# New engine orders and PSUM places for a decoder layer on eight cores, with the products of ones moved

**Profiler page.** One profiled execution on the slowest core, in us unless ns is written; L12 is line 12 of the kernel. 1 busy time (PEld: TensorE's weight loads), 2 busy tenths in 40 slices (PEclk: granted clock), 3 DMA queues, 4 the chain that ended last, 5 costly groups with the idle time before them and its releaser, 6 DMA issues.

```text
span 115.7 us, 3728 instructions; the slowest of 8 cores (114.2 to 115.7 us)
## 1 busy us (share of the span) xinstructions
PE 103.5 (89%) x1460; PEld 81.2 (70%) x1460; DVE 82.3 (71%) x207; ACT 75.5 (65%) x133; POOL 36.1 (31%) x45
## 2 busy tenths in 40 slices
PE   0999997998997999999999999899979999999920
PEld 0989775686765867776566757656858799899910
DVE  5003779557334569888799999699698778777981
ACT  4007353577877999996996788466589895785000
POOL 8955103223451121045980042000401220420740
PEclk9999999999999999999999999999999999999997
DMA  2997469557449426950150033000000000000022
GB/s 74 178 219 251 146 151 220 172 129 249 160 121 308 161 53 156 309 184 19 51 181 21 8 128 119 10 0 6 2 6 0 6 0 6 3 3 6 3 71 71
DMA packets 9556, 11.45 MB, mean 99 GB/s; under 512 B 3170, under 2 KB 7746, under 8 KB 9282
## 3 DMA queue, kind: packets, MB, share of 16 engines
q1 hardware_dynamic: 9538, 11.20, 33.8%
HBM read 6.63 MB, written 0.41 MB: 61 GB/s over the span
## 4 chain that ended last, share of the span: by engine, by line
PE 64%; ACT 12%; DVE 10%; issue 5%; POOL 3%; DMA 2%; SPq 1%; POOLq 1%; ACTq 0%; DVEq 0%
PE psum L903 35%; PE psum L1030 9%; PE psum L1014 4%; PE psum L979 4%; ACT w_raw L607 3%; PE psum L1059 3%; PE psum L1143 3%; PE psum L1054 2%; ACT v_c L528 2%; DVE nmax_s L704 2%; DMA qst_c<-qx_parts 2%; ACT kx L506 2%; PE psum L913 2%; DVE nmax_c L710 2%; ACT prob L540 1%
## 5 line engine op out<-in xcount | busy, mean ns | idle before, releaser
L540 ACT ACTIVATE prob<-psum 128x800 f32<-128x800 f32 (+2 forms) x32 | 25.6, 837 | 7.1 <-PE psum L1014 5.7
L710 DVE TENSOR_REDUCE nmax_c<-psum 100x2 f32<-100x722 f32 x32 | 27.7, 902 | 3.0 <-PE psum L979 2.6
L1030 PE MATMUL psum<-prob,v_c 128*32 128x100 f32 (+1 forms) x384 | 12.0, 253 | 0.2 <-issue 0.2
L443 POOL TENSOR_TENSOR power_cross<-mv_cross,exponents 100x2 f32<-100x2 f32 x4 | 3.9, 985 | 25.0 <-DVE mv_cross L787 25.0
L422 POOL TENSOR_TENSOR ctx_parts<-ctx_sb,ctx_parts 128x722 f16<-128x722 f32 x4 | 6.2, 1558 | 15.6 <-ACT ctx_parts L501 15.6
L979 PE MATMUL psum<-kst_c,qst_c 64*100 64x361 f16 x64 | 10.0, 338 | 0.9 <-DMA qst_c<-qx_parts 0.4
L1030 PEld LDWEIGHTS psum<-prob,v_c 128*32 128x32 f32 (+1 forms) x384 | 8.0, 109 | 2.7 <-issue 2.0
L704 DVE TENSOR_REDUCE nmax_s<-psum 100x8 f32<-100x800 f32 x8 | 7.5, 986 | 2.2 <-PE psum L970 2.1
L1014 PE MATMUL psum<-qst_c,kst_c 64*128 64x100 f16 (+1 forms) x192 | 8.0, 209 | 0.8 <-issue 0.7
L903 PE MATMUL psum<-wv_c_parts,ctx_parts 128*128 128x256 f16 (+1 forms) x72 | 8.5, 273 | 0.2 <-issue 0.2
L501 ACT ACTIVATE ctx_parts<-ctx_sb 128x722 f16<-128x722 f32 x4 | 3.2, 805 | 8.0 <-DMA ctx_sb<-in_ctxT 8.0
(11 more groups left out here) (135 smaller groups left out, 225.4 us busy)
## 6 DMA issues: line engine op xcount, KB each, us to landing
kst_c<-kx_parts SPq DMA_DIRECT2D x12, 180.5 KB
ctx_sb<-in_ctxT SPq DMA_DIRECT2D x4, 361.0 KB, 5.4
w_raw<-in_w_up SPq DMA_DIRECT2D x1, 1024.0 KB, 6.8
w_raw<-in_w_down SPq DMA_DIRECT2D x1, 1024.0 KB, 7.1
arena<-q_parts SPq DMA_DIRECT2D x6, 100.0 KB, 2.8
arena<-k_parts SPq DMA_DIRECT2D x6, 100.0 KB, 2.5
qst_c<-qx_parts SPq DMA_DIRECT2D x12, 50.0 KB, 1.9
xT_sb<-in_xT SPq DMA_DIRECT2D x2, 200.0 KB, 5.5
```

What stands on the lines that cost most here:

```text
L443: pool.tensor_tensor(power[kind][:, b, 0:n], mv[kind][:, b, 3 - n:3], exponents[:, first:first + n], ALU.pow)\
L540: act.activation(prob[of_prob[0]][0:keys, :, :], pair(f"{step}_scores", b, u)[0:keys, :, 0:QUAD * TOK], ACT.Exp)\
L710: dve.tensor_reduce(nmax_c[b][:, :, j], pair("cross_max", b, j)[0:TOK, :, 0:CTX], AX.X, ALU.max, negate=True)\
L1030: last = pe.matmul(attn[rows, quad, 0:TOK], v_of(8 * half + 2 * quad + e), probs[0:keys, e, m * TOK:(m + 1) * TOK], start=first and m < HA ...
```

**Old kernel.**

| | before |
|---|---|
| median of 3 executions (lowest to highest), us | 118.26 (117.71 to 118.38) |
| the profiled execution's own time, us | 117.51 |
| its span on the slowest core (all cores), us | 115.7 (114.2 to 115.7) |
| busy: TensorE matmul / weight load, us | 103.5 / 81.2 |
| busy: VectorE / ScalarE / GpSimd, us | 82.3 / 75.5 / 36.1 |
| TensorE's share of the chain that ended last | 64% |
| granted TensorE clock, median of each die | 0.990 and 0.995 |

**Computes.**

```python
# x: (32, 100, 256), ctx: (32, 361, 256); 16 heads of 16; weights 256x256, FFN 256 -> 1024 -> 256
def attention(q_in, kv_in, Wq, bq, Wk, bk, Wv, bv, Wo, bo):       # the self attention has no biases
    q, k, v = heads(q_in @ Wq.T + bq), heads(kv_in @ Wk.T + bk), heads(kv_in @ Wv.T + bv)
    attn = softmax(where(mask, q @ k.T / sqrt(16), -1e8))          # the mask stands in the cross attention only
    return merge(attn @ v) @ Wo.T + bo

def ternary_linear(x, w):
    w_t = sign(w) * (abs(w) > 0.5 * mean(abs(w)))
    return (x / (rms(x) + 1e-8)) @ w_t.T

x = layernorm(x + attention(x, x, ...))
x = layernorm(x + attention(x, ctx, ...))
x = layernorm(x + ternary_linear(gelu(ternary_linear(x, w_up)), w_down))
```

**Modification.**

`ones_set`, which sets the tile of ones, becomes VectorE's first step, ahead of `qset_s`, which zeroes half of the arena. `WARM_UP` goes from 7 to 10 products. The three products ahead of `self_max.3.1` are gone, and two now stand ahead of `q_self.0`. TensorE projects the keys of the first two batches before their queries. `down.1` comes ahead of `up.3`. Beyond that the orders of all five engines, the PSUM banks and the buffers of the exponentials are new throughout; VectorE for instance sets two of the cross attention's query rows (`qset.2`, `qset.0`) in the head, and the DMA queue loads xT0 first. The functions that the tables call are unchanged.

```diff
--- before.py
+++ after.py
...
-WARM_UP = 7
-FILL = {("self_max", 3, 1): 3, ("self_scores", 0, 0): 4, ("cross_scores", 0, 0): 2}
+WARM_UP = 10
+FILL = {("q_self", 0, 0): 2, ("self_scores", 0, 0): 4, ("cross_scores", 0, 0): 2}
...
-q_self.0:2 k_self.0:0 q_self.1:4 k_self.1:5 v_ctx.0:01 v_self.0:3 self_max.0.1:01 self_max.1.1:23 self_max.1.0:45
+k_self.0:0 q_self.0:3 q_self.1:4 k_self.1:5 v_ctx.0:01 v_self.0:2 self_max.0.1:01 self_max.1.1:23 self_max.1.0:45
 self_max.0.0:01 any_keys.0:7 k_ctx.0:23 self_max_row.0:0 k_ctx.1:45 self_max.3.1:23 self_max.2.1:01 self_scores.0.0:23
-self_max.3.0:45 self_scores.0.1:01 self_max.2.0:23 self_values.0.0 self_values.0.1 self_scores.1.0:45
...
-up.3.0:1 up.3.1:2 down.1:5 gram.2:1 down.2:3 gram.3:5 down.3:2
+self_scores.0.1:45 self_max.3.0:01 self_max.2.0:23 self_values.0.0 self_values.0.1 self_scores.1.0:45
+self_scores.1.1:01 self_max_row.1:7 self_turn.0:3 v_self.1:2 self_norm_turn.0:0 self_values.1.0 self_values.1.1
+self_out.0:7 self_scores.2.0:23 self_scores.2.1:45 self_turn.1:7 self_scores.3.0:01 self_values.2.0 self_norm_turn.1:3
+self_values.2.1 x1_turn.0:7 self_scores.3.1:23 self_turn.2:5 q_cross.0:4 self_norm_turn.2:7 self_out.1:0 k_ctx.2:23
...
+cross_out.2:3 ffn_in.1:4 up.0.1:2 cross_turn.3:5 up.0.0:3 up.1.1:2 cross_norm_turn.3:4 up.1.0:1 cross_out.3:4 gram.0:5
+ffn_in.2:3 down.0:1 up.2.0:3 up.2.1:5 gram.1:2 ffn_in.3:0 down.1:4 up.3.1:2 up.3.0:3 gram.2:1 down.2:4 gram.3:2
+down.3:5
...
-ctx_hi.0 q_hi.0 k_hi.0 w_hi.wv_c k_hi.1 q_hi.1 vc_copy.0 w_hi.wk_c v_copy.0 ctx_hi.1 kx_hi.0 kx_32.0 kx_hi.1 kx_32.1
...
+k_hi.0 ctx_hi.0 q_hi.0 w_hi.wv_c k_hi.1 q_hi.1 vc_copy.0 w_hi.wk_c v_copy.0 ctx_hi.1 kx_hi.0 kx_32.0 kx_hi.1 kx_32.1
...
-qset_s.0 ones_set.0 q_lo.0 vs_ones.0 k_lo.0 w_lo.wv_c q_lo.1 spare.0 mask_prep.0 k_lo.1 w_lo.wk_c smax_red.0.1
...
+ones_set.0 qset_s.0 spare.0 k_lo.0 vs_ones.0 q_lo.0 w_lo.wv_c mask_prep.0 qset.2 q_lo.1 diag_set.0 k_lo.1 qset.0
+w_lo.wk_c smax_red.0.1 smax_red.1.1 smax_red.1.0 smax_red.0.0 query_table.0 srow_hi.0 srow_lo.0 smax_red.3.1
+smax_red.2.1 smax_red.3.0 smax_red.2.0 srow_hi.1 srow_lo.1 self_recip.0 self_o_norm.0 self_resid.0 self_stats.0
...
-stack_ones.2 stack_ones.3 stack_ones.1 vc_ones.2 vc_ones.0 stack_ones.0 ctx_lo.0 init_ident.0 ctx_lo.1 kx_lo.1
...
+vc_ones.0 stack_ones.0 init_ident.0 vc_ones.2 stack_ones.1 ctx_lo.0 vc_ones.1 ctx_lo.1 stack_ones.3 stack_ones.2
...
-load.wq_s load.xT0 load.wk_s load.mask load.ctx0 load.xT1 load.wv_c load.wk_c load.wv_s q_stack.0.0 k_stack.0.1
-q_stack.0.2 k_stack.0.2 q_stack.0.1 k_stack.0.0 load.ctx1 load.bk q_stack.1.1 k_stack.1.0 load.ctx2 load.bq load.bv
...
+load.xT0 load.wk_s load.wq_s load.mask load.ctx0 load.xT1 load.wv_c load.wv_s load.wk_c q_stack.0.1 q_stack.0.0
+k_stack.0.2 q_stack.0.2 k_stack.0.0 k_stack.0.1 load.ctx1 load.bv load.bk k_stack.1.1 load.wo_s q_stack.1.2 load.bq
+q_stack.1.1 q_stack.1.0 k_stack.1.0 k_stack.1.2 mask_dma.0 load.ctx2 srow_dma.0.0 srow_dma.0.1 load.wq_c k_cstack.1.0
```

More of the change, by code:

```diff
@@ L58 @@
[L58 to L77, removed]
@@ L78 @@
-ffn_in.0:5 cross_values.3.4 cross_values.3.5 cross_out.2:1 ffn_in.1:7 cross_turn.3:0 up.0.0:4 up.0.1:1
-cross_norm_turn.3:5 up.1.1:0 cross_out.3:4 up.1.0:2 gram.0:1 ffn_in.2:3 down.0:5 up.2.0:2 ffn_in.3:1 up.2.1:4 gram.1:0
-up.3.0:1 up.3.1:2 down.1:5 gram.2:1 down.2:3 gram.3:5 down.3:2
+self_scores.0.1:45 self_max.3.0:01 self_max.2.0:23 self_values.0.0 self_values.0.1 self_scores.1.0:45
+self_scores.1.1:01 self_max_row.1:7 self_turn.0:3 v_self.1:2 self_norm_turn.0:0 self_values.1.0 self_values.1.1
@@ new lines @@
+self_out.0:7 self_scores.2.0:23 self_scores.2.1:45 self_turn.1:7 self_scores.3.0:01 self_values.2.0 self_norm_turn.1:3
+self_values.2.1 x1_turn.0:7 self_scores.3.1:23 self_turn.2:5 q_cross.0:4 self_norm_turn.2:7 self_out.1:0 k_ctx.2:23
+self_out.2:1 x1_turn.1:4 self_values.3.0 self_values.3.1 cross_max.0.1:01 cross_max.0.7:45 q_cross.1:7 self_turn.3:1
+cross_max.0.4:23 v_ctx.1:45 cross_max.0.5:01 self_norm_turn.3:3 x1_turn.2:2 cross_max.0.3:45 cross_max.0.2:01
+q_cross.2:2 self_out.3:7 cross_max.0.6:45 cross_max.0.0:23 v_ctx.2:01 cross_max.1.3:23 cross_max_row.0:7
@@ new lines @@
+cross_max.1.0:45 k_ctx.3:01 cross_max.1.2:45 w_sum.0:7 cross_max.1.5:23 cross_scores.0.0:45 w_sum.1:7 cross_max.1.1:01
+cross_scores.0.1:23 cross_max.1.7:45 cross_values.0.0 cross_max.1.6:23 cross_scores.0.2:01 cross_max.1.4:45
+cross_values.0.1 cross_scores.0.3:23 cross_max.2.7:01 cross_values.0.2 cross_max_row.1:7 cross_max.2.0:45
+cross_scores.0.4:23 cross_max.2.1:01 cross_values.0.3 x1_turn.3:7 cross_scores.0.5:23 cross_max.2.4:01 q_cross.3:7
+cross_max.2.5:45 cross_max.2.6:23 cross_scores.1.0:01 cross_values.0.4 cross_values.0.5 cross_max.2.2:45
@@ new lines @@
+cross_scores.1.1:01 cross_max.2.3:23 cross_turn.0:7 cross_scores.1.2:45 cross_values.1.0 cross_scores.1.3:01
+cross_scores.1.4:23 cross_max_row.2:5 cross_values.1.1 cross_values.1.2 cross_max.3.0:01 cross_max.3.4:45
+cross_scores.1.5:23 cross_norm_turn.0:7 cross_values.1.3 cross_max.3.7:01 cross_values.1.4 cross_values.1.5
+cross_max.3.6:45 cross_max.3.5:23 cross_scores.2.0:01 cross_out.0:7 cross_scores.2.1:23 cross_max.3.1:01
+cross_values.2.0 cross_scores.2.2:45 cross_max.3.3:23 cross_scores.2.3:01 cross_values.2.1 cross_max.3.2:45
@@ new lines @@
+cross_values.2.2 cross_scores.2.4:23 cross_scores.2.5:01 cross_values.2.3 cross_max_row.3:4 cross_turn.1:7 v_ctx.3:01
+cross_norm_turn.1:2 cross_values.2.4 cross_values.2.5 cross_scores.3.0:23 cross_scores.3.1:45 cross_scores.3.2:01
+cross_out.1:7 cross_scores.3.3:23 cross_values.3.0 cross_values.3.1 cross_turn.2:7 cross_scores.3.4:45
+cross_scores.3.5:01 cross_values.3.2 cross_values.3.3 cross_norm_turn.2:4 ffn_in.0:5 cross_values.3.4 cross_values.3.5
+cross_out.2:3 ffn_in.1:4 up.0.1:2 cross_turn.3:5 up.0.0:3 up.1.1:2 cross_norm_turn.3:4 up.1.0:1 cross_out.3:4 gram.0:5
@@ L81 @@
+ffn_in.2:3 down.0:1 up.2.0:3 up.2.1:5 gram.1:2 ffn_in.3:0 down.1:4 up.3.1:2 up.3.0:3 gram.2:1 down.2:4 gram.3:2
+down.3:5
 """
 ACT_TABLE = """
-ctx_hi.0 q_hi.0 k_hi.0 w_hi.wv_c k_hi.1 q_hi.1 vc_copy.0 w_hi.wk_c v_copy.0 ctx_hi.1 kx_hi.0 kx_32.0 kx_hi.1 kx_32.1
-self_exp.0.0:0 self_exp.0.1:4 self_attn_copy.0 self_exp.1.0:0 ctx_hi.2 self_exp.1.1:2 self_oT.0 self_attn_copy.1
-v_copy.1 self_exp.2.0:1 self_exp.2.1:2 self_norm.0 self_attn_copy.2 self_oT.1 x1T_copy.0 self_exp.3.0:0 self_exp.3.1:3
-qx_32.0 qx_hi.0 self_oT.2 wsign.0 self_norm.1 kx_hi.2 x1T_copy.1 self_attn_copy.3 kx_32.2 wabs.0 qx_32.1 self_norm.2
@@ L87 @@
[L87 to L91, removed]
@@ L92 @@
-cross_exp.3.4:3 cross_exp.3.5:2 xnT_hi.0 xn_scale.1 cross_attn_copy.3 gelu_table.0 xnT_hi.1 gelu.0.0 h_hi.0.0 gelu.0.1
-h_hi.0.1 xn_scale.2 gelu.1.0 xnT_hi.2 gelu.1.1 h_hi.1.0 h_hi.1.1 xn_scale.3 gelu.2.0 xnT_hi.3 h_hi.2.0 gelu.2.1
-h_hi.2.1 gelu.3.0 gelu.3.1 h_hi.3.1 h_hi.3.0
+k_hi.0 ctx_hi.0 q_hi.0 w_hi.wv_c k_hi.1 q_hi.1 vc_copy.0 w_hi.wk_c v_copy.0 ctx_hi.1 kx_hi.0 kx_32.0 kx_hi.1 kx_32.1
+self_exp.0.0:2 self_exp.0.1:4 self_attn_copy.0 ctx_hi.2 self_exp.1.1:4 self_exp.1.0:1 v_copy.1 self_oT.0
@@ new lines @@
+self_attn_copy.1 self_exp.2.0:2 self_exp.2.1:1 self_norm.0 self_oT.1 self_attn_copy.2 x1T_copy.0 self_exp.3.0:3
+self_exp.3.1:0 qx_32.0 qx_hi.0 self_oT.2 wsign.0 self_norm.1 kx_hi.2 x1T_copy.1 kx_32.2 self_attn_copy.3 wabs.0
+qx_32.1 self_norm.2 vc_copy.1 x1T_copy.2 self_oT.3 qx_hi.1 qx_32.2 ctx_hi.3 wsign.1 vc_copy.2 qx_hi.2 wabs.1 kx_hi.3
+kx_32.3 cross_exp.0.0:3 cross_exp.0.1:1 self_norm.3 cross_exp.0.2:0 cross_exp.0.3:2 cross_exp.0.4:1 x1T_copy.3
+cross_exp.0.5:0 qx_32.3 qx_hi.3 cross_exp.1.0:3 cross_attn_copy.0 cross_exp.1.1:4 cross_exp.1.2:2 cross_exp.1.3:1
@@ new lines @@
+cross_exp.1.4:0 cross_exp.1.5:3 cross_attn_copy.1 cross_exp.2.0:3 cross_exp.2.1:0 cross_exp.2.2:4 cross_exp.2.3:2
+cross_exp.2.5:4 cross_exp.2.4:2 vc_copy.3 xn_scale.0 cross_attn_copy.2 cross_exp.3.0:0 cross_exp.3.1:2 cross_exp.3.2:4
+cross_exp.3.3:1 cross_exp.3.4:0 cross_exp.3.5:2 xn_scale.1 xnT_hi.0 cross_attn_copy.3 gelu_table.0 xnT_hi.1 gelu.0.1
+h_hi.0.1 gelu.0.0 h_hi.0.0 gelu.1.1 h_hi.1.1 gelu.1.0 xn_scale.2 xnT_hi.2 h_hi.1.0 gelu.2.0 xn_scale.3 xnT_hi.3
+h_hi.2.0 gelu.2.1 h_hi.2.1 gelu.3.1 gelu.3.0 h_hi.3.0 h_hi.3.1
@@ L102 @@
-self_shift.2 qset.3 self_recip.3 cmax_red.0.4 self_o_norm.3 qset.2 cmax_red.0.5 cmax_red.0.2 cmax_red.0.3 self_resid.3
-cmax_red.0.6 self_stats.3 self_aggr.3 cmax_red.0.0 crow_hi.0 crow_lo.0 cmax_red.1.3 cmax_red.1.0 self_veps.3
-cmax_red.1.2 self_shift.3 w_thr.0 cmax_red.1.5 w_thr.1 cmax_red.1.1 cmax_red.1.7 cmax_red.1.6 cmax_red.1.4
-cmax_red.2.7 crow_hi.1 crow_lo.1 cmax_red.2.1 cmax_red.2.0 cmax_red.2.4 cmax_red.2.5 cmax_red.2.6 cmax_red.2.2
-cmax_red.2.3 tern.1.2 cross_recip.0 cross_o_norm.0 crow_hi.2 crow_lo.2 cmax_red.3.0 cmax_red.3.4 cmax_red.3.7
@@ new lines @@
+w_lo.wk_c smax_red.0.1 smax_red.1.1 smax_red.1.0 smax_red.0.0 query_table.0 srow_hi.0 srow_lo.0 smax_red.3.1
+smax_red.2.1 smax_red.3.0 smax_red.2.0 srow_hi.1 srow_lo.1 self_recip.0 self_o_norm.0 self_resid.0 self_stats.0
```

(41 more changed lines are left out.)

**Effect.** Change in run time: +2.0%.

The changed kernel is slower. Its time relative to the kernel before is 1.0196, with a 95% interval of 1.0139 to 1.0253: 118.15 us before (median of 6 executions), some 120.5 us after.

The account below looks back on a forecast made before the run. The prediction took TensorE to bound the kernel almost everywhere. Its terms, -0.7 + 0.5 - 0.5 - 0.2, summed to -0.9 us, of which it kept 0.7: 117.6 us from 118.26, range 116.3 to 119.2.

Parts of the forecast that it names:

- TensorE bounds the middle, so little is to be had there: Middle: TensorE computes 24.04 of 25.00 us, so new orders and PSUM places recover at most the last few tenths, or lose some.
- the first projection gets quick: minus 0.7: Head: with TensorE busy 1.3 us earlier, a good part of 1.2 us of slow running in the first projection goes, minus 0.7 us.
- Two products in the head: plus 0.5: Head: the two added products are four more passes at the quick rate of 0.83/6 us, plus 0.5 us.
- Three products removed: minus 0.5: Ahead of the third batch's self maxima: 0.83 us of products go, part may return as waiting for stacked rows, minus 0.5 us.
- Reordering in the middle: minus 0.2, by estimate: Middle of the kernel: the new orders were put at a gain of 0.2 us, by estimate.
- The other side, at 119.2 us: Middle: TensorE waits for PSUM banks or DMAs, some 0.3 us in several places; removed products become waits; chance of slower 0.22.

**Why the prediction was wrong.**

It forecast 117.6 us and a faster kernel, with 119.2 as the upper end; the kernel took some 120.5 us, 2% more than before.

**The main cause.** The new orders delay TensorE in two places ahead of 45 us, and the two together are the loss. First, the score rows of the self attention (row maxima sent back by DMA, without which no self scores can start) come late: the first self scores start 9.5 us behind the first self maxima instead of 8.8, because a 256 KB load and a 361 KB load were put ahead of small copies in the DMA queue and because VectorE makes the rows behind a step that waits for a late bias. Second, with three swapped pairs of steps (two on TensorE, one on VectorE) on the way through the self attention's output the stretch up to the first cross maxima takes 18.9 us instead of 18.1 (18.6 on most cores). With both undone in the changed kernel the two stretches were 8.7 and 18.0 us, and the time was 117.6 us, no slower than before; all PSUM places, the products of ones and the other engines' orders stayed as changed, while the whole DMA order behind the head went back.

How the loss divides between the two is open. With only the rows made late in the kernel before, the ratio was 1.0085. With only the DMA order and the bias step undone in the changed kernel it was 1.0112 instead of 1.0196, and that kernel lost some 0.5 us at the head, since its first loads no longer fitted. With the swaps alone undone, rows still late, the kernel took 118.9 us; its cores at a granted clock of 0.98 or more were 0.7 us longer than those of the kernel before beside it, where the changed kernel's average 116.9 us against some 115 before. By the same measure the changed kernel with only the rows moved early was 0.3 us longer than the kernel before beside it (13 readings in three executions). In these readings, which come from different chips, moving the rows early took back 1.6 of some 1.9 us and undoing the swaps 1.2, so the two do not simply add up. A part that belongs to neither alone is the half-clock slice told below. Which of the three swaps matters most was not tried one by one.

Point by point:

- *TensorE bounds the middle, so little is to be had there.* Right: 24.26 of 25 us busy after, 24.04 before, and the part behind 45 us changed by 0.3 us only, to the good. Ahead of 45 us the new orders lost 1.6 us in the mean over the cores.
- *The warm-up starts near 1.4 us and ends near 6.2; nothing starts earlier, but the first projection gets quick: minus 0.7.* The mechanism is right: warm-up from 1.05 to 5.50 us, first projection at 5.97 us, and it took 1.62 us instead of 2.74. The Trainium skill (TensorE: Matmul & The Clock Gate, What's actually happening) says that the array's default state is the throttled one and that activity releases it. The trace agrees, with 2.74 us for eight matmuls right behind a late warm-up and 1.62 behind an early one (only the durations show it: the granted clock reads 1.00 in both heads). As a term of the sum it measured zero: with the new products of ones alone in the kernel before the ratio was 0.9993 (0.9949 to 1.0037), because the next projection waits for the second half of x, 0.46 us there and 0.73 in the changed kernel. The prediction named loads as a floor, and still kept the gain.
- *Two products in the head: plus 0.5.* They took 0.61 us, ahead of a projection behind which TensorE waits 0.73 us for x anyway. The same ratio covers them: zero.
- *Three products removed: minus 0.5.* Zero, by the same ratio. Their 0.83 us became 0.73 us of waiting for row copies. They had stood in a wait, so the line before which they stood should have been read as a line that waits.
- *Reordering in the middle: minus 0.2, by estimate.* **This is the step that failed.** It covered all the new orders with one guess of a gain, and those orders cost some 2.3 us (120.5 against 118.15, with the products of ones at zero). The SP and VectorE tables were in the diff: `load.wo_s` and `load.ctx2` ahead of the score rows, `query_table` ahead of `srow_hi`. The kernel before keeps TensorE busy with four products of ones right ahead of the first self scores, and the scores follow them without a wait, so a delay of the rows had to land on TensorE.
- *The other side, at 119.2 us:* it named the right kind, a DMA that today just arrives and removed products that turn into waits, at too small a price. The slowest core adds to it. In the profiled execution core 2 had, behind its waits of 1.25, 1.30 and 0.55 us, some 3 us at half clock:

```profile
PE   6897989855999998999998998999999999999920
...
PEclk9999999999599999999999999999999999999998
```

Core 2 took 19.9 us from the first self scores to the first cross maxima, other cores 18.6: about 1.3 us on the core that sets the time. Such a half-clock slice stands in the profiled executions on 1 core of the changed kernel, 2 with the three products put back, 1 of the kernel before with late rows, 6 with the swaps alone undone (rows late) and 1 with the rows moved early (behind waits of 1.14 and 0.91 us). It stands on none of 40 cores of the kernel before, of that with the new products alone or the new DMA order alone, and of the changed kernel with the old DMA order or both causes undone. That fits waits that let the clock fall; no run varied the wait alone, so it is not shown.
